# A two-layer recurrence woven with two expert layers: how TensorE's passes are dealt to the steps, and which engine normalises

**Profile.** One profiled execution on the slowest core, in us unless ns is written; L12 is line 12 of the kernel. 1 busy time (PEld: TensorE's weight loads), 2 busy tenths in 40 slices (PEclk: granted clock), 3 DMA queues, 4 the chain that ended last, 5 costly groups with the idle time before them and its releaser, 6 DMA issues.

```text
span 957.2 us, 35265 instructions
## 1 busy us (share of the span) xinstructions
PE 906.2 (95%) x11742; PEld 751.0 (78%) x11742; DVE 814.3 (85%) x5138; ACT 462.8 (48%) x2786; POOL 232.6 (24%) x582
## 2 busy tenths in 40 slices
PE   5779999999999999999999999999999999999987
PEld 5667788888888888888888888878888888887777
DVE  5677888899999999998999999999999997877654
ACT  5323444455555555555555555555555554443333
POOL 4222121414132322313131413132221311110110
PEclk9899999999999999999999999999999999999999
DMA  7000000000000000000000000000000000000000
GB/s 230 22 2 4 2 5 2 6 2 6 5 3 8 2 8 3 7 3 8 3 8 3 9 2 3 8 3 8 3 8 3 5 3 4 3 5 2 4 2 7
DMA packets 12583, 10.16 MB, mean 11 GB/s; under 512 B 2065, under 2 KB 11633, under 8 KB 12401
## 3 DMA queue, kind: packets, MB, share of 16 engines
q1 hardware_dynamic: 12400, 7.89, 2.9%
HBM read 6.84 MB, written 1.05 MB: 8 GB/s over the span
## 4 chain that ended last, share of the span: by engine, by line
PE 76%; DVE 12%; issue 5%; ACT 4%; DMA 2%; SPq 1%; POOL 0%; DVEq 0%
PE gu L1044 31%; PE zb L1090 22%; PE dn L1068 20%; DVE hist L918 7%; ACT feed L686 3%; DVE feed L949 1%; DVE hidden L870 1%; DMA out<-acc_b 1%; DMA w<-expert_up 1%; PE zb L971 1%; PE zb L974 1%; PE zb L992 1%; DVE acc_a L888 1%; DVE acc_b L888 1%; ACT silu L692 1%
## 5 line engine op out<-in xcount | busy, mean ns | idle before, releaser
L686 ACT ACTIVATE feed<-zb 128x4 f32<-128x4 f32 x2048 | 286.0, 178 | 447.6 <-PE zb L1090 443.1
L1044 PE MATMUL gu<-xs,w_hi 128*128 128x256 f16 (+3 forms) x2160 | 422.6, 268 | 13.9 <-DVE hidden L870 7.5
L918 DVE TENSOR_TENSOR_SCAN hist<-coef,feed 128x24 f16<-128x24 f32 x2048 | 324.6, 196 | 68.8 <-ACT feed L686 38.5
L1090 PEld LDWEIGHTS zb<-hist,wh_hi 128*128 128x128 f16 x4096 | 257.2, 96 | 146.6 <-DVE hist L918 103.9
L1090 PE MATMUL zb<-hist,wh_hi 128*128 128x2 f16 x4096 | 340.5, 170 | 24.3 <-DVE hist L918 13.8
L1068 PE MATMUL dn<-wd,hidden 128*128 128x128 f32 (+1 forms) x1974 | 358.0, 282 | 0.3
L1044 PE MATMUL gu<-xs,w_lo 128*128 128x256 f16 (+3 forms) x1080 | 287.1, 268 | 0.0
L1068 PEld LDWEIGHTS dn<-wd,hidden 128*128 128x128 f32 (+1 forms) x1974 | 279.9, 191 | 5.4 <-DVE hidden L870 0.7
L1090 PE MATMUL zb<-hist,wh_lo 128*128 128x2 f16 x2048 | 271.3, 164 | 0.0
L870 DVE SCALAR_TENSOR_TENSOR hidden<-gu,silu 128x128 f32<-128x128 f32 (+1 forms) x864 | 236.6, 274 | 18.6 <-ACT silu L692 17.5
L949 DVE TENSOR_TENSOR feed<-hist 128x16 f32<-128x16 f16 (+1 forms) x1099 | 197.7, 180 | 36.8 <-DVE hist L918 1.8
(11 more groups left out here) (125 smaller groups left out, 537.2 us busy)
## 6 DMA issues: line engine op xcount, KB each, us to landing
w<-expert_gate SPq DMA_DIRECT2D x3, 352.0 KB, 5.9
w<-expert_up SPq DMA_DIRECT2D x3, 352.0 KB, 7.0
x<-x SPq DMA_DIRECT2D x32, 32.0 KB, 2.1
wd<-expert_down SPq DMA_DIRECT2D x4, 256.0 KB, 6.3
out<-acc_b SPq DMA_DIRECT2D x32, 32.0 KB, 1.8
wd<-expert_down SPq DMA_DIRECT2D x2, 192.0 KB, 7.8
w<-expert_gate SPq DMA_DIRECT2D x2, 176.0 KB, 6.1
w<-expert_up SPq DMA_DIRECT2D x2, 176.0 KB, 6.5
```

Of the source, the lines that this page charges most:

```text
L686: act.activation(c_slots, z.unsqueeze(2).to_broadcast([P, SEQS, 2]), ACT.Tanh, scale=1.0 / Z_SCALE).then_inc(c_ready[l], 1)
L918: dve.tensor_tensor_scan(out=hist[:, place(g, l):place(g, l) + STATE], data0=at_step(coef[l][d % 2], t), data1=feed[g % 2][:, l].rearrange ...
L1044: mm = pe.matmul(dst, part[g][:, r], src[:, low, c], start=(g == 0 and p == 0), stop=(p == last), skip_group_check=True)
L1090: mm = pe.matmul(z, wh16[w][:, l, :], hist[:, place(g - 1, l) + slot:place(g - 1, l) + STATE:SLOTS], start=False, stop=(n == 2), skip_grou ...
```

**Timings so far.**

| | before |
|---|---|
| time, median of 3 (lowest to highest) | 958.8 us (958.59 to 959.36) |
| profiled execution: time, span | 959.04 us, 957.2 us |
| TensorE matmuls busy | 906.2 us (95%) |
| TensorE weight loads busy | 751.0 us (78%) |
| VectorE busy | 814.3 us (85%); 92.33 of the 100 us from 460 to 560 |
| ScalarE busy | 462.8 us (48%); 52.90 of the 100 us from 460 to 560 |
| GpSimd busy | 232.6 us (24%) |
| granted TensorE clock, share of full | 0.994 |
| chain that ended last | TensorE 76%, VectorE 12%, issue 5%, ScalarE 4% |
| tanh of a step (L686), mean | 178 ns |
| silu of a job (L692), mean | 334 ns |
| a normalisation on ScalarE (`y`, L644), mean | 483 ns |
| weighted addition (L888), mean | 349 ns |

**Task.**

```python
x = x + 0.5 * ffn(layernorm(x))            # 2048 tokens
x = x + rnn(layernorm(x))
x = x + 0.5 * ffn(layernorm(x))            # the same weights as the first

def ffn(x):                                # width 352, 8 experts, top 2, and one shared
    probs = softmax(x @ gate_w.T)
    comb = top-2 probabilities, normed to sum 1, at their experts, else 0
    f = lambda x, g, u, d: (silu(x @ g.T) * (x @ u.T)) @ d.T
    return f(x, shared) + sum over e of f(x, expert e) * comb[:, e]

def rnn(x):                                # twice, each layer: 1024 steps in a row
    u, v = split(layernorm(x) * g + b) @ W_in.T + b_in
    gate = sigmoid(u_t); cand = tanh(v_t + h @ W_h.T + b_h)
    h = gate * cand + (1 - gate) * h
    return x + (h @ W_out.T + b_out)
```

**Modification.** The dealing of passes to the steps counts whole passes, at most five a step with those of the small stages (a step that has more than four passes left over from its share may take more); where a down product of two passes doesn't fit, a gate or up pass is put there. The weighted additions go to the step of the next seven in which VectorE has the least to do by a table of estimates. The places of the small stages are new. Three of the four normalisations of VectorE and the four gate pieces of each tile move to ScalarE; GpSimd makes one more number for each normalisation. The guard of the gate is a scale in place of a maximum.

```diff
-ROOM = 5.2
-TAKEN = {8: 2, 10: 2.5, 11: 2, 15: 1.6, 21: 2, 23: 2.5, 24: 2, 27: 1.6, 36: 2, 39: 1.2, 43: 2, 46: 1.2}
-DVE_BUSY = (13, 15, 25, 27, 39, 51)
+MOST, ROOM = 5, 4.9
+VECTOR_ROOM, VECTOR_FRONT = 404, 290
+
+PASSES = dict(turned=1.2, project_v=2, project_u=2, project_b=0.6, read_out=1.6, logits=0.5)
+VECTOR_NS = dict(stats_x=210, moments_x=110, normed=250, y=220, stats_y=210, moments_y=110, x=220, stats=210,
+                 moments=110, low=210, top_logit=90, total=90, inv_total=90, top_probs=90, top_index=180,
+                 inv_pair=80, inverse=160)
+MULTIPLY_NS, GATHER_NS = 200, 275
+
+REACH = 7
 EPS = 1e-5
 GUARD = 1e-20
 X_SCALE = 16.0
...
 
 
-AT_IN1 = dict(stats_x=1, moments_x=2, normed=10, gate0=26, gate1=27,
-              inverse0=28, inverse1=36, inverse2=44, inverse3=45, inverse4=58, inverse5=62,
-              inverse6=66, inverse7=69,
-              rstd_y=3, rstd_x=6, biased=22, saved=40,
-              turned=17, project_v=21, project_u=23, project_b=23, y=20, affine=18, gate_tanh=24)
-AT_IN2 = dict(read_out=31, y=31, stats_y=32, moments_y=34, normed=40, gate0=51, inverse0=52, gate1=61,
-              inverse1=65, inverse2=74, inverse3=75, inverse4=80, inverse5=86, inverse6=90, inverse7=104,
-              biased=33, rstd_y=35,
-              turned=43, project_v=47, project_u=49, project_b=49, affine=44, gate_tanh=50)
+AT_IN1 = dict(stats_x=3, moments_x=4, rstd_y=5, rstd_x=7, normed=9, turned=12, affine=15, project_v=18,
+              project_b=19, project_u=19, y=19, gate_tanh=21, biased=22, gate0=23, inverse0=25, gate1=31,
+              saved=40, inverse1=42, inverse2=49, inverse3=74, inverse4=83, inverse5=97, inverse6=109,
+              inverse7=125)
+AT_IN2 = dict(read_out=31, y=31, biased=33, stats_y=33, moments_y=35, rstd_y=36, normed=41, turned=43,
+              affine=44, project_v=46, project_b=48, project_u=48, gate_tanh=49, gate0=51, inverse0=52,
+              gate1=61, inverse1=61, inverse2=65, inverse3=69, inverse4=71, inverse5=86, inverse6=89,
+              inverse7=121)
 AT_JOIN = dict(read_out=55, x=55)
 AT_FFN = dict(
-    a=dict(stats=72, moments=76, normed=84, low=103, top_logit=99, total=108, inv_total=111,
-           top_probs=115, top_index=116, inv_pair=122,
-           rstd=77, exps=100, probs=112, pair=116, mix=123,
-           turned=87, logits=93, high=88, full=89, logits_copied=96),
-    b=dict(stats=56, moments=57, normed=70, low=79, top_logit=83, total=93, inv_total=94,
-           top_probs=98, top_index=100, inv_pair=107,
-           rstd=58, exps=84, probs=95, pair=99, mix=108,
-           turned=73, logits=79, high=74, full=75, logits_copied=82))
+    a=dict(stats=45, moments=46, rstd=47, normed=57, turned=62, high=64, full=65, logits=68, logits_copied=75,
+           top_logit=103, exps=104, low=105, total=111, inv_total=112, probs=113, top_probs=115, pair=116,
+           top_index=119, inv_pair=122, mix=123),
+    b=dict(stats=59, moments=62, rstd=63, normed=67, turned=70, high=72, full=73, logits=75, low=77,
+           logits_copied=80, top_logit=81, exps=82, total=91, inv_total=94, probs=95, top_probs=99, pair=100,
+           top_index=101, inv_pair=115, mix=116))
 
...
 IN1 = dict(
-    dve=["stats_x", "moments_x", "normed", "gate0", "gate1", *(f"inverse{n}" for n in range(PIECES))],
+    dve=["stats_x", "moments_x", "normed", *(f"inverse{n}" for n in range(PIECES))],
     pool=["var_y", "rstd_y", "eps_x", "rstd_x", "shift", "biased", "saved"],
     pe=["turned", "projected"],
-    act=["affine", "y", "gate_tanh"])
+    act=["affine", "y", "gate_tanh", "gate0", "gate1"])
 IN2 = dict(
-    dve=["y", "stats_y", "moments_y", "normed", "gate0", "inverse0", "gate1",
-         *(f"inverse{n}" for n in range(1, PIECES))],
-    pool=["biased", "eps_y", "rstd_y"],
+    dve=["y", "stats_y", "moments_y", *(f"inverse{n}" for n in range(PIECES))],
+    pool=["biased", "eps_y", "rstd_y", "shift"],
     pe=["read_out", "turned", "projected"],
-    act=["affine", "gate_tanh"])
+    act=["normed", "affine", "gate_tanh", "gate0", "gate1"])
 JOIN = dict(dve=["x"], pool=[], pe=["read_out"], act=[])
 FFN_IN = dict(
-    dve=["stats", "moments", "normed", "top_logit", "total", "inv_total", "top_probs",
+    dve=["stats", "moments", "top_logit", "total", "inv_total", "top_probs",
          "top_index", "inv_pair"],
-    pool=["eps", "rstd", "shifted", "exps", "probs", "pair", "guarded", "weights", "index_f",
+    pool=["eps", "rstd", "shift", "shifted", "exps", "probs", "pair", "guarded", "weights", "index_f",
           "first", "second", "mix"],
     pe=["turned", "logits"],
-    act=["high", "full", "logits_copied"])
+    act=["normed", "high", "full", "logits_copied"])
...
@@ -314,46 +318,79 @@
 
             return SECOND_SPAN if n == 0 else SPAN
 
+        tables = (IN1, AT_IN1), (IN2, AT_IN2), (JOIN, AT_JOIN), (FFN_IN, AT_FFN["a"]), (FFN_IN, AT_FFN["b"])
+        taken = [0.0] * STEPS
+        vector = [[0, 0] for _ in range(STEPS)]
+        for stage_steps, at in tables:
+            for step, passes in PASSES.items():
+                if step in at:
+                    taken[at[step] // 2 % STEPS] += passes
+            for step in stage_steps["dve"] + (["low"] if "low" in at else []):
+                vector[at[step] // 2 % STEPS][at[step] % 2] += VECTOR_NS[step.rstrip("01234567")]
+
         def deal(n):
 
             first, end = span_of(n)
-            room = [ROOM - TAKEN.get(slot % STEPS, 0) for slot in range(first, end + STEPS)]
+            room = [ROOM - taken[slot % STEPS] for slot in range(first, end + STEPS)]
             if n == 0:
                 room[:START - first] = [much + SECOND_ROOM for much in room[:START - first]]
             share = 10 * JOBS / sum(room[:end - first])
-            slots, slot, left = [], 0, room[0] * share
-            while len(slots) < 10 * (JOBS + BEHIND):
-                while left < 0.5:
+            todo = [(j, u) for j in range(JOBS + BEHIND) for u in range(10) if u not in (1, 3)]
+            dealt, slot, left, used = {}, 0, room[0] * share, taken[first % STEPS]
+            while todo:
+                down = todo[0][1] in (0, 2)
+                size = 2 if down else 1
+                if left >= size - 0.5 and (used + size <= MOST or left > 4):
+                    unit = todo.pop(0)
+                elif left >= 0.5 and down and used + 1 <= MOST:
+                    unit = next(unit for unit in todo if unit[1] > 3) if any(unit[1] > 3 for unit in todo) else todo[0]
+                    todo.remove(unit)
+                    size = 1 if unit[1] > 3 else 2
+                else:
                     slot += 1
                     left += room[slot] * share
-                slots.append(n * STEPS + first + slot)
-                left -= 1
-            return slots
+                    used = taken[(first + slot) % STEPS]
+                    continue
+                dealt[unit] = n * STEPS + first + slot
+                left -= size
+                used += size
+            return dealt
 
         def plan():
 
             products, silus, multiplies = {}, {}, {h: {} for h in "ab"}
             downs, gathers = {h: {} for h in "ab"}, {h: {} for h in "ab"}
             units = {n: deal(n) for n in range(-1, TILES + 3)}
-            busy = {units[n][10 * j + 9] + 1 for n in units for j in range(JOBS)}
+            busy = {}
+
+            def load(slot):
+                return busy.setdefault(slot, list(vector[slot % STEPS]))
+
             for n, slots in units.items():
                 for j in range(JOBS):
                     for p in range(6):
-                        products.setdefault(slots[10 * j + 4 + p], {}).setdefault((n, j), []).append(p)
-                    made = slots[10 * j + 9] + 1
+                        products.setdefault(slots[j, 4 + p], {}).setdefault((n, j), []).append(p)
+                    made = max(slots[j, 4 + p] for p in range(6)) + 1
                     silus.setdefault(2 * made, []).append((n, j))
-                    down = dict(a=slots[10 * (j + BEHIND)], b=slots[10 * (j + BEHIND) + 2])
                     for m, h in enumerate("ab"):
                         multiplies[h].setdefault(2 * made + 1 + m, []).append((n, j))
-                        downs[h].setdefault(2 * down[h] + 1, []).append((n, j))
-                    if j % CHUNKS == CHUNKS - 1:
-                        slot = down["b"]
-                        for h in "ab":
-                            slot += 1
-                            while 3 <= n <= TILES + 1 and (slot in busy or slot % STEPS in DVE_BUSY):
-                                slot += 1
-                            busy.add(slot)
-                            gathers[h].setdefault(2 * slot + 1, []).append((n, j))
+                        load(made + m)[1 - m] += MULTIPLY_NS
+                        downs[h].setdefault(2 * slots[j + BEHIND, 2 * m] + 1, []).append((n, j))
+            for n, slots in units.items():
```

(86 more changed lines are left out.)

**Forecast.** It took the recurrence's chain with TensorE's uneven passes as the bound, VectorE as second limit. The two 33 us gains were not added; 4 us for ScalarE, uneven gathers, start and tail left 28: 958.8 - 28 = 931 us, range 914 to 951.

**Outcome.** The edit cost 6.2% of the run time.

With the change the kernel took 1018.61 us (1016.61 to 1019.41, 4 runs), against 958.69 us of the kernel before in the same comparison: ratio 1.0619, 95% interval 1.0605 to 1.0632. It is 60 us slower; the forecast was 28 us faster.

The account below looks back on a forecast made before the run.

Parts of the forecast that it names:

- 33 us for the cap: Steady recurrence steps: capping at five passes returns half the excess over 0.74 us, 0.03 us on some 1,100 steps, 33 us.
- 33 us from VectorE's relief: VectorE, second limit: four gate pieces and three normalisations leave each tile, 2.1 us, 33 us over 16 tiles; not added.
- ScalarE's cost: Seven pieces a tile moved to ScalarE: some stand before a tanh or silu and delay the chain, 4 us.
- The adverse case: ScalarE pieces add 34 us to the chain, weighted additions hold the down bank: about 965 us; slower by over 0.2%: 0.12.

**Why the prediction was wrong.**

**The main cause.** The new dealing fills a step's gap with the next gate/up pass when a down product doesn't fit, and that pass was the first of a job. It needs a PSUM bank that VectorE frees in the same step, behind the scans. TensorE works in order, so the small products of the recurrence's next step wait behind it, and everything of the recurrence behind them. Six of 27 jobs of a tile met that multiplication so, in steps of 1.21 to 1.53 us where 0.74 to 0.85 us had been enough. With no first pass pulled ahead and all else changed, the kernel took 974.8 us in place of 1018.6, and TensorE's wait for that multiplication fell from 48.0 to 6.4 us. With the new dealing alone the kernel before went from 959 to 1002 us (one run), and with the order kept back to 970.

**A second cause.** The change puts each weighted addition of an expert's result into the least loaded of seven steps of VectorE. Two a tile landed just ahead of the down product that waits for them. With the pulled passes out and the search for that step ended one step sooner, the kernel took 966.0 us, 8.8 us less than without the second edit.

**The step that failed: only loads were counted.** The prediction took the cap as moving passes from heavy steps to light ones, and priced the change by how much each step holds. Which pass stands in a step decides whose result it waits for, and the prediction did not ask it of the pulled pass, though the rule was in the diff. It needed no trace: the steps of each job's first pass and of the multiplication it waits for can be listed from the dealing before and after, and were at least one step apart in every job before and zero in six jobs after. These six steps alone took 7.82 us a tile in place of 4.68, 50 us over 16 tiles, where the prediction had a gain.

**33 us for the cap: mis-sized.** The prediction took the mean step of 0.803 us, called the chain's own time 0.74 us, laid the excess to steps with too many passes and expected half of it back, 0.03 us on each of some 1,100 steps. That heavy steps make the excess it read off one of them, from 504.54 us, which took 1.05 us with six passes. VectorE had stalled in it, as the timeline of the kernel before shows:

```profile
505.04 0.18 DVE L949 TENSOR_TENSOR feed<-hist 128x16 f32<-128x16 f16 x1 [0.28 <-issue]
505.32 0.31 DVE L918 TENSOR_TENSOR_SCAN hist<-coef,feed 128x24 f16<-128x24 f32 x2
```

The same step of the tile before, with the same six passes, took 0.86 us (from 453.03 to 453.89). Over the steady part the nine steps of six passes of a tile took 849 ns on average, the 25 of about five 805, the 30 lighter ones 767. So only nine of 64 steps were heavy, and most of the excess lay elsewhere: even nine steps brought from 849 to 805 ns for nothing are 9 x 0.044 x 16 = 6.3 us. With the cap alone and the order kept, the kernel was 11 us slower than before, not 33 us faster. The loss stands in the steps whose VectorE list holds a job's two multiplications: 877 ns on average against 819 before, 27 of them a tile, while the 37 others gave 12 ns each back. A step in which the two multiplications now meet a normalisation went from 835 to 989 ns. This is read from traces; no run moved the small stages alone to the new dealing.

**33 us from VectorE's relief: wrong.** VectorE was busy 92% of the time in the steady part, and the prediction took that for a limit. With the normalisations and the gate on ScalarE alone, VectorE was busy 17.2 us less and the kernel gained 1.3 us. So the busy share was no measure of what a shorter list would give: what counts is what stands ahead of a scan or of the addition behind it in a step. Two steps gained 0.25 us each and their neighbours gave half of it back. Of one of these two gains 0.2 us was not the list's at all but a wait of VectorE beside an operation of GpSimd, which moved from a scan of that step to the addition that opens the next.

**ScalarE's cost: small, as forecast.** The prediction put 4 us on the seven pieces; they took 0.42 to 0.43 us (gate) and 0.48 to 0.49 us (normalisation) each. Their cost was not measured by itself, but the kernel with them alone was 1.3 us faster, so it can't have been large. The adverse case, 965 us, fell 54 us short of the 1018.6 us. It laid most of its loss to ScalarE's pieces. Its other part, weighted additions that hold up down products, was real, at 8.8 us, and the pulled gate/up pass was not in it.

**The end of the kernel.** With both faults out the kernel is 0.6% slower than before, 966.0 us against 959.5. From the first to the last step of the recurrence it takes 880.0 us against 877.6, and behind it 39.5 against 35.4. Most of these 4 us the traces explain. The first weighted addition of the last tile must wait until the sum of the tile before is stored, and this store stands behind that sum's last addition:

```profile
939.49 0.34 DVE L936 SCALAR_TENSOR_TENSOR acc_b<-dn,comb_b,acc_b 128x128 f32<-128x128 f32 x1
939.86 1.11 SPq L474 DMA_DIRECT2D out<-acc_b  x2
...
943.52 0.29 DVE L936 SCALAR_TENSOR_TENSOR acc_b<-dn,x 128x128 f32<-128x128 f32 x1 [3.33 <-DMA out<-acc_b]
944.06 0.23 PE L1093 MATMUL gu<-xs,w_hi 128*128 128x128 f16 x1 [3.03 <-DVE hidden L918]
```

In the kernel before VectorE waited 1.25 us there and TensorE 1.20. All three kernels with the new places and the new rule for the additions have a wait of 3.3 to 3.8 us for this store, the four with the old ones 1.2 to 1.5. Behind the wait TensorE's granted clock was 0.50 of full from 945 to 948 us, in a stretch in which it was full in the kernel before. The wait makes 1.8 us of the 4, and half the clock over these 3 us by an estimate 1.5 more.

**What stays open.** Whether the new places or the rule for the additions makes that last addition late was not tried apart. And it was not tried what would have made the levelled steps shorter than those before.

**What to carry to other kernels.**

When work is dealt to an engine that runs in order, check each moved piece against what it waits for before counting loads: one piece that waits holds everything behind it, here a recurrence, and six such pieces a tile cost 44 us. Price a kind of step from its median over all its repetitions, not from one row of a timeline, since one instance can hold a stall of its own. And taking work from an engine that is busy 92% of the time may give next to nothing: ask in which step the work stands, and what would start earlier without it.

**What the runs showed of the hardware.**

- VectorE stood still now and then for no reason that the profile names ("issue", 0.28 us before the addition at 505.04). The same step a tile earlier was through in 0.86 us instead of 1.05.
- VectorE waited beside GpSimd: a scan that began 50 ns after GpSimd's addition of 128 x 128 took 466 ns in place of 203 and ended some 60 ns after it, in seven of nine tiles of the steady part. With the normalisations on ScalarE GpSimd's operation came later, and an addition of VectorE took 381 ns in place of 181 beside it, and the scan 207.
- After TensorE had stood still for 3.03 us near the kernel's end, its granted clock was 0.50 of full for about 3 us (945 to 948 us).
- ScalarE took longer than VectorE for the same piece: 483 against 334 ns for a normalisation of 128 x 128, and 423 against 271 ns for a gate piece that writes 128 x 128 with a stride.
